# Part of a head's solve and output moved from the end of one head step into the levels of the next, in an 8-core linear-attention layer

## The chip, the cores and the metric

One Trainium2 chip, all 8 cores, each with two of the 16 sequences. The time is the device time of the slowest core in microseconds. PE is TensorE, DVE is VectorE, ACT is ScalarE, POOL is GpSimd, SP is SyncE.

## The reference

For x of shape 16 x 256 x 256: layer norm, then x plus a gated linear attention with 16 heads of 128 (a delta rule) plus a small feed-forward net with ternary weights. The attention, cut to what matters:

```python
q = short_conv(xn @ Wq, conv_q); k = short_conv(xn @ Wk, conv_k); v = short_conv(xn @ Wv, conv_v)
g = exp(-softplus(xn @ Wfa @ Wfb + dt_bias) * exp(A_log)); beta = sigmoid(xn @ Wb)
q = l2norm(q) * DK ** -0.5; k = l2norm(k)
def step(S, inp):
    qt, kt, vt, gt, bt = inp
    S = S * gt[..., None]
    pred = einsum('bhk,bhkv->bhv', kt, S)
    delta = (vt - pred) * bt[..., None]
    S = S + kt[..., None] * delta[:, :, None, :]
    return S, einsum('bhk,bhkv->bhv', qt, S)
o = o * rsqrt(mean(o * o) + EPS) * norm_w * sigmoid(xn @ Wga @ Wgb)
x + o @ Wo + ffn(xn)
```

## The kernel before

Each core holds 512 tokens (two sequences of 256, four chunks of 128) with the head's 128 channels on the partitions. The recurrence isn't stepped: the decayed products of keys with keys and with queries are built in eight levels (1, 2, 4, ... 128 tokens), each a set of matmuls on the keys KL and on the keys and queries KQ. Between two levels `up` multiplies KQ (DVE, L1169) and KL and the decays G (POOL, L1496 and L1504) by decays. From the levels' matrices a triangular matrix is inverted by doubling (`inv_m`, `inv_t`, for h = 2, 4, 8, 16, 32, then `inv_m64`, `inv_t64`), and then the head is solved.

The solve of a head, in order: `solve_0` (PE L525, first half of each sequence), `solve_x` (PE L532: what the first half does to the second), `cross` (DVE L1249: R = Vn - that), `solve_1` (PE L540, second half), `solve(…, 1)` (ACT L942: U scaled), `output` (PE L548 to L550, 12 matmuls into bank bS), `out_sq` (ACT L955: squares), `out_squares` (POOL L1514), `gate_out` (DVE L1256: OGr, which needs the gate sg), `out_norms` (PE L566, then DVE L1261: st), `scales` (POOL L1535: rr), `spread` (PE L573), `scale_out` (DVE L1266: OG). `head_out` (PE L719) is the output projection; all of it runs in the last head's step and after it.

The order is written out by hand, one list for each engine. Each engine runs its list strictly in order, and every instruction waits on semaphores. 16 head steps follow each other. Step `a` has five heads in flight: a itself (its levels), b = a-1 (its inverse and solve), c = a+1 (projections, convolutions, gate, level 1), d = a-2 (norm and scale of its output) and e = a+2 (its weights are split into a high and a low part, ACT L961 and POOL L1541). In a step PE does, for h in 2 to 32: `inv_m(b)`, the level of a, `inv_t(b)`, and between them dense work: the k, q and v projections of c (`three`, L368 to L370, three matmuls for each of two row blocks) and `gate2(b)` (L560). Then come `inv_m64(b)` (L508), `level64(a)` (L451), `inv_t64(b)` (L517), `level128(a)` (L459), `solve_0(b)`, `v_turn(a)` (L415), `key_norms(c)`, `diagonal(c)`, `solve_x(b)`, `level(c, 1)`, `solve_1(b)`, `proj_g(e)` and `output(b)`. I cut the steps at the first matmul of `v_turn`.

The DVE's list holds `first(c)` (L1139: KQ of level 1), three `conv` operations for each of k, q and v (L1133), `norms(c)` (L1150 to L1156), the masks (L1185, L1189, L1197, L1206) and the inverse's steps (L1224, L1228, L1232, L1239, L1242). ACT's list holds the taps of the convolutions (L812), the gate (L817 to L834) with a table load on either side (L801, L805), and copies out of PSUM (L878 and others). POOL's holds `small_cols` (L1483: sm, which `gate_parts` of ACT waits for), `scaled_masks` (L1527: mb), `gate_sum` (L1509) and `norms` (L1520). SP loads the weights of head u+2 (`load_w`) once `wh_lo` of the head before says that POOL has read the one buffer wraw, and the gate weights wgb behind them.

Bank bS is shared: `inv_t32` writes the Tx part into it, `output`, `out_norms` and `spread` use it too, so `inv_t32` waits for `og_ok` of the head before. The PSUM bank bM takes `inv_m`, `solve_0`, `solve_x` and `solve_1`.

Behind step 15 an epilogue runs the inverse and solve of head 15, with the output projections of the other heads between.

Of the kernel before, what the change touches and what calls it, by code (L numbers as in the profile page):

```python
# [90 lines left out]
def build(nc, x_d, wh_d, wgb_d, sm_d, wfg_d, wb_d, wo_d, nw_d, wup_d, wgt_d, wdn_d, const_d, out_d):  # L91

    ctx = ExitStack()
    with ctx:  # L94
# [44 lines left out]
        def free_slots(h0, n):  # L139
# [31 lines left out]
        qsq = [sb(f"qsq{p}", [P, TOK]) for p in range(2)]  # L171
# [47 lines left out]
            "POOL": ["wh_lo", "sm_ok", "g_sum", "os_ok", "kl2", "kl4", "kl8", "kl16", "kl32", "kl64", "kl128", "nh_ok",  # L219
# [54 lines left out]
        def older(eng, u, *names):  # L274

            for n in names:
                if u.n > 1:
                    eng.wait_ge(S[n], value(n, u.n - 2))

# [82 lines left out]
        def _(pe):  # L362
# [9 lines left out]
            def proj_g(u, p):  # L372

                now(pe, u, "wh_lo")
# [115 lines left out]
            def inv_t32(u):  # L490

                now(pe, u, "m32_ok", "s16_ok")
                if u.h == 0:
                    pe.wait_ge(S["res_ok"], 2)
                before(pe, u, "og_ok")
                for c, _, first_rows, second_rows in joins():
# [3 lines left out]
                    last = mm(bS[first_rows, c * SB:(c + 1) * SB], M[second_rows, c, :], whole, start=True, stop=True)  # L500
# [27 lines left out]
            def solve_x(u, p):  # L528

                now(pe, u, "u0_ok", "ax_ok")  # L530
                for b in range(NB):
                    last = mm(bM[:, (2 + b) * P:(3 + b) * P], AXc[p][:, b, 0:P], U[:, 2 * b, :],  # L532
                              start=True, stop=True)
                last.then_inc(S["x_mm"], 1)

            def solve_1(u):

                now(pe, u, "r_ok")
                for b in range(NB):
                    last = mm(bM[:, b * P:(b + 1) * P], Tx[:, 2 * b + 1, :], R[:, b, :], start=True, stop=True)  # L540
# [36 lines left out]
            def step(a, b, c, d, e, p):  # L577
# [12 lines left out]
                for h in INVERSE:  # L590
# [17 lines left out]
                    level_outputs(a.h, f"t{h}")  # L608
                if b:
# [14 lines left out]
                if b:  # L624
                    solve_x(b, 1 - p)
# [4 lines left out]
                if b:  # L630
                    solve_1(b)
# [3 lines left out]
                if b:  # L635
                    output(b, 1 - p)
# [132 lines left out]
            for h in INVERSE:  # L769
                inv_m32(b, 1) if h == 32 else inv_m(b, 1, h)  # L770
                if h == 2:
                    out_norms(d)
                if h == 4:
                    spread(d)
                outputs(INVERSE_OUTPUTS, f"m{h}")
# [894 lines left out]
```

## Time and profile before

| | |
|---|---|
| median of 2 runs | 575.71 us (570.42 and 581.01) |
| the profiled execution: its own time | 578.93 us |
| its span, slowest core (core 0) | 577.0 us; cores from 567.3 to 577.0 |
| granted TensorE clock, mean per core | 0.902 to 0.916 |
| prologue, up to the first `v_turn` | 86.7 us |
| 15 intervals between the 16 `v_turn` | 448.3 us |
| behind the last `v_turn` | 42.0 us |

The difference between the execution's own time and its span is 1.9 us. The profile shows one execution, on the slowest core. Engines can be busy side by side, so busy shares do not add up; a stretch is bound by the wait that ends last in it. A PE clock of 1.00 is 2.4 GHz, and 0.50 is 1.2 GHz; a stretch between them had part of each. A windows row gives the stretch, its length, the busy time of PE, PEld (weight loads), DVE, ACT and POOL with their instructions, the granted clock and the DMA.

### The profile page before, as it was taken

What the parts mean: (1) busy time and instruction counts of PE and PEld (TensorE: products, weight loads), DVE (VectorE), ACT (ScalarE), POOL (GpSimd) and SP (SyncE); (2) the same over time, 40 slices, a digit from 0 to 9 for tenths busy, and PEclk for the clock granted to TensorE, in tenths of its full rate; (3) what the DMA queues carried; (4) which work ended last, traced back from release to release, by engine and by line L of the source; (5) the groups of instructions that cost most, each with busy time, mean ns of one, the idle gap of its engine ahead of it and who ended that gap; (6) DMA issues with size and microseconds to landing.
All of it is one profiled execution on the core that took longest, in us unless ns stands there. A gap on an engine that the chain in (4) does not pass through costs nothing. (4 is left out here: it accounts for less than half of the span.)

```text
span 577.0 us, 25808 instructions; the slowest of 8 cores (567.3 to 577.0 us)
## 1 busy us (share of the span) xinstructions
PE 473.2 (82%) x10834; PEld 358.1 (62%) x10834; DVE 407.0 (71%) x966; ACT 340.0 (59%) x765; POOL 304.6 (53%) x422
## 2 busy tenths in 40 slices
PE   1865878797988887989896969888887979899996
PEld 1554775665756666667674747566565757577774
DVE  5998767777787977776668686677777676855122
ACT  2546656665776775767665666656666756632410
POOL 2166755555576665565665564646565556464101
PEclk9989879797999897979799897879797989999999
DMA  8710010101010101010101001010101000000001
GB/s 240 268 38 2 2 33 4 39 4 39 4 41 4 39 3 40 4 39 4 39 3 39 4 7 35 6 36 5 39 3 39 4 7 4 8 3 7 2 2 37
DMA packets 6450, 16.96 MB, mean 29 GB/s; under 512 B 960, under 2 KB 3264, under 8 KB 5824
## 3 DMA queue, kind: packets, MB, share of 16 engines
q1 hardware_dynamic: 6336, 15.32, 8.5%
q8 instruction: 87, 1.43, 1.0%
q14 instruction: 27, 0.22, 0.1%
HBM read 14.79 MB, written 0.52 MB: 27 GB/s over the span
## 5 line engine op out<-in xcount | busy, mean ns | idle before, releaser
L1133 DVE SCALAR_TENSOR_TENSOR acc<-bank,sm,acc 128x510 f32<-128x510 f32 x144 | 106.7, 741 | 29.0 <-ACT acc L812 27.8
L1496 POOL TENSOR_TENSOR G<-G 128x256 f32<-128x256 f32 (+2 forms) x96 | 57.9, 603 | 108.6 <-PE bank L434 50.1
L1169 DVE TENSOR_TENSOR KQ<-KQ,G 128x512 f32<-128x512 f32 (+1 forms) x112 | 95.0, 848 | 27.9 <-PE bank L451 13.6
L1504 POOL TENSOR_TENSOR KL<-KL,G 128x256 f32<-128x256 f32 x96 | 64.5, 672 | 32.0 <-PE bank L451 32.0
L878 ACT ACTIVATE M<-bank 128x128 f32<-128x128 f32 x80 | 21.9, 273 | 70.3 <-PE bank L468 55.7
L368 PE MATMUL bank<-xh,whi 128*128 128x512 f32 x96 | 49.1, 511 | 6.3 <-DVE acc L1133 6.3
L1514 POOL TENSOR_TENSOR osq<-osq,qsq 128x512 f32<-128x512 f32 x16 | 20.5, 1281 | 61.6 <-ACT osq L955 61.6
L468 PEld LDWEIGHTS bank<-Tm,L 32*32 32x32 f32 x2048 | 23.3, 107 | 32.9 <-issue 31.2
L942 ACT ACTIVATE U<-bank,b 128x128 f32<-128x128 f32 x64 | 20.0, 364 | 35.2 <-PE bank L540 18.0
L1527 POOL TENSOR_TENSOR mb<-cst,b2n 128x64 f32<-128x64 f32 x80 | 28.1, 367 | 22.8 <-DVE b2n L1156 22.8
L468 PE MATMUL bank<-Tm,L 32*32 32x32 f32 x2048 | 30.4, 195 | 11.1 <-DVE Tm L1224 8.1
L1541 POOL TENSOR_TENSOR wlo<-wraw,whi 128x896 fp32r<-128x896 f32 x16 | 35.1, 2191 | 7.4 <-ACT whi L961 7.4
L369 PE MATMUL bank<-xl,whi 128*128 128x512 f32 x96 | 38.6, 402 | 0.0
L370 PE MATMUL bank<-xh,wlo 128*128 128x512 f32 x96 | 38.5, 401 | 0.0
L479 PE MATMUL bank<-M,Tt 32*32 32x32 f32 x2048 | 31.2, 196 | 7.5 <-issue 6.9
L434 PE MATMUL bank<-KQ,KL 128*32 128x32 f32 x2048 | 31.4, 201 | 6.0 <-issue 5.6
L719 PE MATMUL bank<-wo,OG 128*128 128x256 f32 x128 | 34.9, 397 | 0.8 <-DVE OG L1266 0.8
L812 ACT ACTIVATE acc<-bank,sm 128x512 f32<-128x512 f32 x48 | 32.5, 678 | 4.5 <-issue 2.7
L1139 DVE TENSOR_TENSOR KQ<-kq,G 128x1024 f32<-128x1024 f32 x16 | 19.7, 1230 | 20.3 <-PE bank L459 20.3
L434 PEld LDWEIGHTS bank<-KQ,KL 128*32 128x32 f32 x2048 | 24.0, 113 | 16.1 <-issue 13.9
L459 PE MATMUL bank<-KQ,KL 128*128 128x256 f32 x64 | 29.1, 602 | 5.3 <-issue 3.0
L479 PEld LDWEIGHTS bank<-M,Tt 32*32 32x32 f32 x2048 | 24.1, 108 | 14.8 <-issue 10.8
(165 smaller groups left out, 1271.4 us busy)
## 6 DMA issues: line engine op xcount, KB each, us to landing
wraw<-wh_dram SPq DMA_DIRECT2D x16, 448.0 KB, 3.3
wo<-wo_dram SPq DMA_DIRECT2D x1, 2048.0 KB, 20.1
slots<-wup_dram SPq DMA_DIRECT2D x1, 1024.0 KB, 9.5
slots<-wgt_dram SPq DMA_DIRECT2D x1, 1024.0 KB, 12.3
slots<-wdn_dram SPq DMA_DIRECT2D x1, 1024.0 KB, 14.9
wgb<-wgb_dram SPq DMA_DIRECT2D x16, 64.0 KB, 1.8
xt<-x_dram SPq DMA_DIRECT2D x1, 512.0 KB, 5.0
out_dram<-xt SPq DMA_DIRECT2D x2, 256.0 KB, 2.0
```

The lines of the kernel that those rows point to most:

```text
L368: mm(bnk[:, :], whi[p][:, cols], hi, start=first, stop=False)
L369: mm(bnk[:, :], whi[p][:, cols], lo, start=False, stop=False)
L370: return mm(bnk[:, :], wlo[p][:, cols], hi, start=False, stop=last)
L434: last = mm(bnk[rows, c * SB:(c + 1) * SB].rearrange("p (k n h) -> p k n h", k=2, h=h), left[:, t0:t0 + SB], right, start=True, stop=True)
L468: last = mm(bM[rows, c * SB:(c + 1) * SB], L[p][rows, LEVELS.index(h), c, :], Tm[rows, c, :], start=True, stop=True)
L479: last = mm(bT[rows, c * SB:(c + 1) * SB], Tt[rows, c, :], M[rows, c, :], start=True, stop=True)
L719: last = mm(out_cols(out_bank, c), OG[:, u.h, c * P:(c + 1) * P], wo[:, u.h, :], start=(u.h == 0 and c % 2 == 0), stop=(u.h == HEADS - 1 a ...
L1133: STT(a, s, sm[:, c0 + 3 - j:c0 + 4 - j], a, ALU.mult, ALU.add).then_inc(S[f"cv{j}_{n}"], 1)
L1169: TT2(o, o, g, ALU.mult).then_inc(S[f"kq{2 * h}"], 1)
L1496: GT(G[2 * h][:, :].unsqueeze(2), g2[:, :, 0, :], g2[:, :, 1, :], ALU.mult)
L1504: GT(o, s, g, ALU.mult).then_inc(S[f"kl{2 * h}"], 1)
L1541: GT(wlo[p][:, :], wraw[:, :], whi[p][:, :].bitcast(F32), ALU.subtract).then_inc(S["wh_lo"], 1)
```

## The change

On all four engines, in every step that has a head d: `solve_x`, `cross`, `solve_1`, `solve(…, 1)`, `output`, `out_sq` and `gate_out` leave the end of the step where the head is b and run in the next one, where it is d: `solve_x` behind the first k projection and level 2, `solve_1` at h = 4, `output` at h = 8, `out_sq` on ACT behind `query_squares`, `gate_out` on DVE at h = 16, `out_squares` on POOL behind `up(a, 16)`. `out_norms` goes from h = 2 to behind h = 32, DVE's part of it behind `masks64`, `scales` on POOL behind `up(a, 64)`, `spread` from h = 4 to the step's end, `scale_out` to the end of DVE's step. `solve_x` and `solve_1` write bank bS and `inv_t32` writes bT. The wait on `og_ok` goes from `inv_t32` to `solve_x`. POOL's one subtraction of 896 columns becomes four, of 128, 256, 256 and 256 columns: two where the one was, one behind `scales`, one behind `scaled_masks(c, 0)`. Only the first signals `wf_lo`, for the gate projection; the last signals `wh_lo`, which the k projection and SP's next load wait for. The squared queries get a third buffer.

```diff
-        qsq = [sb(f"qsq{p}", [P, TOK]) for p in range(2)]
+        qsq = [sb(f"qsq{i}", [P, TOK]) for i in range(3)]
...
             def proj_g(u, p):
-                now(pe, u, "wh_lo")
+                now(pe, u, "wf_lo")
...
                 if t == 0:
+                    if n == "k":
+                        now(pe, u, "wh_lo")
...
                 now(pe, u, f"ev{h}", f"t{h // 2}_ok")
+                if h == 2:
+                    before(pe, u, "u0_ok")
...
                 now(pe, u, "m32_ok", "s16_ok")
-                if u.h == 0:
-                    pe.wait_ge(S["res_ok"], 2)
-                before(pe, u, "og_ok")
...
-                    last = mm(bS[first_rows, c * SB:(c + 1) * SB], M[second_rows, c, :], whole, start=True, stop=True)
+                    last = mm(bT[first_rows, (NC + c) * SB:(NC + c + 1) * SB], M[second_rows, c, :], whole, start=True, stop=True)
...
                 now(pe, u, "u0_ok", "ax_ok")
+                before(pe, u, "og_ok")
+                if u.h == 0:
+                    pe.wait_ge(S["res_ok"], 2)
                 for b in range(NB):
-                    last = mm(bM[:, (2 + b) * P:(3 + b) * P], AXc[p][:, b, 0:P], U[:, 2 * b, :],
+                    last = mm(bS[:, b * P:(b + 1) * P], AXc[p][:, b, 0:P], U[:, 2 * b, :],
...
                     level32(a) if h == 32 else level(a, h)
-                    if d and h == 2:
-                        out_norms(d)
                     if h > 2:
                         dense(fill[h][0])
+                    if d and h == 2:
+                        solve_x(d, p)
                     if d and h == 4:
-                        spread(d)
+                        solve_1(d)
+                    if d and h == 8:
+                        output(d, p)
...
+                if d:
+                    out_norms(d)
                 if b:
                     inv_m64(b, 1 - p)
...
                     diagonal(c)
-                if b:
-                    solve_x(b, 1 - p)
                 if c:
                     level(c, 1)
...
-                if b:
-                    solve_1(b)
+                if d:
+                    spread(d)
                 level_outputs(a.h, "u1")
                 if e:
                     proj_g(e, p)
-                if b:
-                    output(b, 1 - p)
... (ACT's step)
                 if b:
                     inv_m(b, 4)
+                if d:
+                    solve(d, p, 1)
                 if c and a.h > 0:
                     gate_exp(c)
                     gate_ln(c)
...
-                query_squares(a, p)
+                query_squares(a)
+                if d:
+                    out_sq(d)
...
                 v_norm(a, p)
-                if b:
-                    solve(b, 1 - p, 1)
                 queries(a, p)
                 if c:
                     odd_keys(c)
-                if b:
-                    out_sq(b)
... (DVE's step)
                     up(a, h)
-                    if h == 2 and d:
-                        out_norms(d)
                     if c:
                         between(fill[h][0])
                     if b:
                         inv_t32(b) if h == 32 else inv_t(b, h)
+                    if h == 2 and d:
+                        cross(d, p)
                     masks32(a, p) if h == 32 else masks(a, p, h)
                     spare(a.h, h)
-                    if h == 4 and d:
-                        scale_out(d)
+                    if h == 16 and d:
+                        gate_out(d)
...
                 masks64(a, p)
+                if d:
+                    out_norms(d)
...
-                if b:
-                    cross(b, 1 - p)
...
-                if b:
-                    gate_out(b)
+                if d:
+                    scale_out(d)
... (POOL's step)
                 scaled_masks(a, 1)
-                if d:
-                    scales(d)
...
                 up(a, 16)
                 spare(a.h, 16)
+                if d:
+                    out_squares(d)
                 output_weights(a)
                 up(a, 32)
                 spare(a.h, 32)
                 if e:
-                    split(e, p)
+                    split_gate(e, p)
+                    split_keys(p)
                 if c and a.h == 0:
                     gate_sum(c)
                 up(a, 64)
+                if d:
+                    scales(d)
+                if e:
+                    split_queries(p)
                 spare(a.h, 64)
                 if c:
                     up(c, 1)
                     scaled_masks(c, 0)
-                if b:
-                    out_squares(b, 1 - p)
+                if e:
+                    split_values(e, p)
```

In the epilogue head 14's `solve_x`, `solve_1` and `output` run at h = 2, 4 and 8, its `out_norms` behind h = 32 and its `spread` behind `solve_0(15)`.

## Rows read from the trace of the kernel before

**Rows 1.** The page: the span, the engines' busy time

```profile
span 577.0 us, 25808 instructions; the slowest of 8 cores (567.3 to 577.0 us)
...
PE 473.2 (82%) x10834; PEld 358.1 (62%) x10834; DVE 407.0 (71%) x966; ACT 340.0 (59%) x765; POOL 304.6 (53%) x422
```

**Rows 2.** Windows of steps 2, 8 and 13 (length; busy by engine; clock)

```profile
143.85:170.63 26.78, 23.16 (x656) 17.21 (x656) 21.54 (x57) 19.45 (x44) 17.34 (x26) 1.00 0.06 17
...
321.21:352.26 31.05, 25.95 (x656) 19.57 (x656) 22.91 (x57) 19.97 (x45) 17.65 (x26) 0.88 0.07 20
...
477.09:504.98 27.89, 24.75 (x656) 18.52 (x656) 21.42 (x57) 19.24 (x44) 15.07 (x25) 0.93 0.02 6
```

**Rows 3.** Waits of the whole span (us in total, times, longest us)

```profile
ACT grel L817 <- POOL sm L1483: 28.0, 15, 3.3
...
PE bank L508 <- DVE Tm L1239: 21.3, 11, 2.5
```

**Rows 4.** Timeline of the step with the longest such wait, at `up(a, 32)`

```profile
343.22 2.10 POOL L1541 TENSOR_TENSOR wlo<-wraw,whi 128x896 fp32r<-128x896 f32 x1
343.46 2.40 DVE L1169 TENSOR_TENSOR KQ<-KQ,G 128x512 f32<-128x512 f32 x1
...
345.89 0.28 DVE L1239 COPY Tm<-bank 32x128 f32<-32x128 f32 x1
...
346.43 1.08 PE L508 MATMUL bank<-Tm,LT 64*64 64x64 f32 x8 [2.28 <-DVE Tm L1239]
```

**Rows 5.** Windows of DVE's L1169 alone, around `up(a, 32)`: steps 4 and 6

```profile
220.00:224.00 4.00, 2.39 (x1) 0.83 0.13 21
...
281.00:283.00 2.00, 0.68 (x1) 0.50 0.16 41
```

**Rows 6.** Windows: the last third of the step of rows 4, and of a quiet step

```profile
164.60:170.63 6.03, 5.08 (x75) 3.77 (x70) 5.08 (x15) 4.68 (x13) 4.11 (x5) 1.00 0.19 50
...
342.08:352.26 10.18, 7.67 (x71) 6.05 (x66) 7.18 (x17) 5.37 (x15) 3.90 (x5) 0.67 0.17 53
```

**Rows 7.** Timeline of DVE and POOL in the quiet step, at its start

```profile
143.34 1.23 DVE L1139 TENSOR_TENSOR KQ<-kq,G 128x1024 f32<-128x1024 f32 x1 [1.55 <-PE bank L459]
...
145.00 0.84 POOL L1504 TENSOR_TENSOR KL<-kq,G 128x256 f32<-128x256 f32 x1
146.99 0.93 POOL L1527 TENSOR_TENSOR mb<-cst,b2n 128x64 f32<-128x64 f32 x2 [1.15 <-DVE b2n L1156]
150.15 1.28 POOL L1514 TENSOR_TENSOR osq<-osq,qsq 128x512 f32<-128x512 f32 x1 [2.23 <-ACT osq L955]
```

**Rows 8.** Timeline of PE in the quiet step: what is moved, by its starts

```profile
145.18 0.71 PE L532 MATMUL bank<-U,AX 128*128 128x128 f32 x4
145.82 0.46 PE L434 MATMUL bank<-KQ,kq 128*32 128x32 f32 x32
146.41 0.71 PE L540 MATMUL bank<-R,Tx 128*128 128x128 f32 x4
146.87 0.48 PE L368 MATMUL bank<-fh,whi 128*128 128x512 f32 x1
...
147.83 0.49 PE L548 MATMUL bank<-AQ,U 128*128 128x128 f32 x2
...
149.37 0.45 PE L468 MATMUL bank<-Tm,L 32*32 32x32 f32 x32
...
155.47 1.05 PE L573 MATMUL bank<-cst,rr 128*128 128x128 f32 x8
```

**Rows 9.** Windows: the DVE from `inv_t(b, 8)` to behind `up(a, 32)`, quiet step

```profile
160.02:166.50 6.48, 5.28 (x160) 3.25 (x159) 6.19 (x18) 4.72 (x9) 4.82 (x8) 1.00 0.06 16
```

**Rows 10.** Groups by line: `gate_out`, `scales`

```profile
L1256 DVE SCALAR_TENSOR_TENSOR OGr<-sg,bank 128x512 f32<-128x512 f32 x16 | 11.0, 688 | 18.8 <-ACT osq L955 18.8
...
L1535 POOL TENSOR_TENSOR rr<-st,cst 128x4 f32<-128x4 f32 x16 | 16.2, 1014 | 1.6 <-DVE st L1261 1.6
```

**Rows 11.** The page: DMA issues (queue, count, KB each, us to landing)

```profile
wraw<-wh_dram SPq DMA_DIRECT2D x16, 448.0 KB, 3.3
```

More of the change, by code:

```diff
@@ L218, in build @@
                       "og_ok"],
-            "POOL": ["wh_lo", "sm_ok", "g_sum", "os_ok", "kl2", "kl4", "kl8", "kl16", "kl32", "kl64", "kl128", "nh_ok",
+            "POOL": ["wf_lo", "wh_lo", "sm_ok", "g_sum", "os_ok", "kl2", "kl4", "kl8", "kl16", "kl32", "kl64", "kl128", "nh_ok",
                      "mb0", "mb1", "mb2", "wo_ok", "rr_ok"],
@@ L278, in older, with oldest @@
                     eng.wait_ge(S[n], value(n, u.n - 2))
+        def oldest(eng, u, *names):
+            for n in names:
+                if u.n > 2:
+                    eng.wait_ge(S[n], value(n, u.n - 3))
         def pipeline(step):
@@ L539, in solve_1 @@
                 for b in range(NB):
-                    last = mm(bM[:, b * P:(b + 1) * P], Tx[:, 2 * b + 1, :], R[:, b, :], start=True, stop=True)
+                    last = mm(bS[:, (2 + b) * P:(3 + b) * P], Tx[:, 2 * b + 1, :], R[:, b, :], start=True, stop=True)
                 last.then_inc(S["u1_mm"], 1)
@@ L770, in _ @@
                 inv_m32(b, 1) if h == 32 else inv_m(b, 1, h)
+                outputs(INVERSE_OUTPUTS, f"m{h}")
                 if h == 2:
-                    out_norms(d)
+                    solve_x(d, 0)
                 if h == 4:
-                    spread(d)
-                outputs(INVERSE_OUTPUTS, f"m{h}")
+                    solve_1(d)
+                if h == 8:
+                    output(d, 0)
                 inv_t32(b) if h == 32 else inv_t(b, h)
                 outputs(INVERSE_OUTPUTS, f"t{h}")
+            out_norms(d)
             inv_m64(b, 1)
@@ L782, in _ @@
             outputs(INVERSE_OUTPUTS, "u0")
+            spread(d)
             solve_x(b, 1)
@@ L941, in solve @@
                     c = 2 * b + part
-                    last = A(U[:, c, :], bM[:, b * P:(b + 1) * P], ACT.Copy, scale=b2[:, u.h, c:c + 1])
+                    src = bM[:, b * P:(b + 1) * P] if part == 0 else bS[:, (2 + b) * P:(3 + b) * P]
+                    last = A(U[:, c, :], src, ACT.Copy, scale=b2[:, u.h, c:c + 1])
                 last.then_inc(S[f"u{part}_ok"], 1)
@@ L1297, in step @@
                 masks64(a, p)
+                if d:
+                    out_norms(d)
                 spare(a.h, 64)
@@ L1460, in _ @@
             for h in INVERSE:
+                inv_t32(b) if h == 32 else inv_t(b, h)
                 if h == 2:
-                    out_norms(d)
-                inv_t32(b) if h == 32 else inv_t(b, h)
-                if h == 4:
-                    scale_out(d)
+                    cross(d, 0)
+                if h == 16:
+                    gate_out(d)
+            out_norms(d)
+            scale_out(d)
             cross(b, 1)
@@ L1509, in gate_sum, with out_squares @@
                 GT(gbuf[:, :], gbuf[:, :], grel[:, :], ALU.add).then_inc(S["g_sum"], 1)
-            def out_squares(u, p):
+            def out_squares(u):
                 now(gp, u, "osq_ok")
-                GT(osq[:, :], osq[:, :], qsq[p][:, :], ALU.add).then_inc(S["os_ok"], 1)
+                GT(osq[:, :], osq[:, :], qsq[u.h % 3][:, :], ALU.add).then_inc(S["os_ok"], 1)
             def norms(u):
@@ L1535, in scales, with split_part, split_gate, split_keys @@
                 GT(rr[:, :], st[:, :], const(K_NHALF, NC), ALU.pow).then_inc(S["rr_ok"], 1)
-            def split(u, p):
+            def split_part(p, w0, w1):
+                cols = slice(w0 * P, w1 * P)
+                return GT(wlo[p][:, cols], wraw[:, cols], whi[p][:, cols].bitcast(F32), ALU.subtract)
+            def split_gate(u, p):
                 now(gp, u, "wh_hi")
                 older(gp, u, "proj_v")
-                GT(wlo[p][:, :], wraw[:, :], whi[p][:, :].bitcast(F32), ALU.subtract).then_inc(S["wh_lo"], 1)
+                split_part(p, W_F, W_K).then_inc(S["wf_lo"], 1)
+            def split_keys(p):
+                split_part(p, W_K, W_Q)
+            def split_queries(p):
+                split_part(p, W_Q, W_V)
+            def split_values(u, p):
+                split_part(p, W_V, W_V + KT).then_inc(S["wh_lo"], 1)
+            def split(u, p):
+                split_gate(u, p)
+                split_keys(p)
+                split_queries(p)
+                split_values(u, p)
             def step(a, b, c, d, e, p):
@@ L1569, in step @@
                 up(a, 64)
+                if d:
+                    scales(d)
+                if e:
+                    split_queries(p)
                 spare(a.h, 64)
```

22 lines of the change are left out of this document (14 added, 8 removed).

## The prediction

> **What bounds the kernel now.** I read the page first, then the windows of the 12 full steps, the waits, and the timeline of two steps. The page [rows 1] says that PE is the busiest engine, 82% of 577.0 us; the rest is idle time, and part of the busy time is slow clock. The windows [rows 2] show how much is at stake. The 12 full steps run from 143.85 to 504.98, 30.1 us each. The quiet one, at clock 1.00, takes 26.78 us with PE busy for 23.16; the step at 321.21 takes 31.05 us at clock 0.88 with PE busy for 25.95. So a step has 23.2 us of PE work at full clock, some 3.6 to 5.1 us of gaps, and in most steps 3 us more from the clock.
>
> Where do the gaps end? In the waits [rows 3] one line stands out for PE: `inv_m64` (L508) waits 11 times for DVE's L1239, 21.3 us in all, up to 2.5 us. The timeline of one of these [rows 4] shows the cause one instruction earlier. DVE's `up(a, 32)` starts at 343.46, 0.24 us behind POOL's `wlo` subtraction, and takes 2.40 us; it ends 0.5 us after POOL's (345.32 against 345.86). In a step where the two don't meet it takes 0.68 us [rows 5]. POOL's 2.10 us instruction holds it up. On this core it happens in 6 of the 12 steps (steps 4, 7, 8, 9, 11 and 12; the row of step 4 and rows 4 are two of them). And it has a tail [rows 6]: the last third of that step has clock 0.67 and takes 10.18 us, that of the quiet step clock 1.00; both begin 20.8 us into the step, and it is 4.15 us longer. The wait, and then the halved clock in the serial part (`inv_m64` to `v_turn`), are the largest loss that one cause explains.
>
> By the Trainium skill, page "TensorE: Matmul & The Clock Gate", section "HAM oscillation", idle stretches that return in every pass of a loop make the clock fall again in every pass. The rows bear that out: 0.67 behind a PE gap of 2.28 us, 1.00 behind the quiet step.
>
> **The change, part by part.** All sums are against the profiled execution's own 578.93 us, 3.2 us above the shown median of 575.71.
>
> *A, POOL's subtraction in four.* 896 columns take 2.10 us [rows 4], 512 take 1.28 [rows 7], so a column costs 2.1 ns and an instruction 0.20 us. The parts are then 0.47, 0.74, 0.74 and 0.74 us, 2.7 in all: 0.6 us more POOL work in a step of which POOL is busy for 17 to 18 of 27 to 31 us [rows 2]. What `up(a, 32)` can meet is one part of up to 0.74 us, not 2.10, and by my walk it comes near the end of the second. The collision falls from 1.72 us (2.40 - 0.68) to between 0 and 0.74; I take 0.3, as both engines arrive there from the same level 32. Six steps give 6 x 1.4 = 8.5 us. This PE idle time can't go altogether: see C.
>
> *B, the clock behind it* [rows 6]. The six steps each lose about 10.18 - 6.03 = 4.15 us in their last third, of which the dependent gap is a part already counted. The slow clock there takes some 0.33 x 10.18 = 3.4 us. If it stays full in half of these steps, that is 3 x 3.4 = 10 us. Bounds: 0 (the clock falls at another gap of the same step) and 6 x 3.4 = 20 us. I take the half, because the step of rows 5 without a collision also ran at 0.50.
>
> *C, the moved work.* No matmul is added or removed. By starts in the quiet step [rows 8], what leaves PE's end of the step is `solve_x` 0.64 us, `solve_1` 0.46 and `output` 1.54 (147.83 to 149.37), 2.64 in all; `spread`, about 1.0, comes in. `inv_m(2)` can so start 1.6 us earlier. DVE's `cross` and `gate_out` go from there with the waits ahead of them. POOL no longer stands idle 2.23 us for `osq` [rows 7] with `small_cols` behind it, so sm, for which ACT waits 15 times for 28.0 us [rows 3], comes earlier by some 2 to 3 us and with it the whole line of gate, tap and convolutions. Each of the moved pieces lands where its partner engine has time to answer: `solve_x` and `solve_1` have a projection and a level between them.
>
> What is late next is the DVE. From `inv_t(b, 8)` to behind `up(a, 32)` it is busy 6.19 of 6.48 us [rows 9] even in the quiet step, and `gate_out`, 0.69 us [rows 10], goes into just this stretch. PE's `inv_m64` waits at its end. So of the 1.6 us by which the levels start earlier, 0.7 is given back, and a gap of about 1 us stays ahead of `inv_m64`, with `out_norms` in front of it. Behind it, `level128` no longer waits for a KL held up by POOL's subtraction. Bounds per step: 0 (all eaten by DVE and by POOL's queue) and 1.6 + 0.4; below 0 only if POOL's queue makes PE wait (R3). I take 0.7, nearest to 1.6 less the `gate_out`: 14 steps x 0.7 = 10 us.
>
> *POOL's queue.* `scales` (1.01 us [rows 10]) and `split_queries` now stand between `up(a, 64)` and `up(c, 1)`, and `split_values` behind the masks: 1.01 + 0.74 + 0.74 = 2.5 us on POOL where it had idle time, and only the last part signals `wh_lo`. Queued behind them are KL of level 2, `small_cols` and, on PE, the k projection. In the quiet step mb is done at 147.92, 4.1 us into the step [rows 7]. With the `scales` and queries part ahead (1.75 us, of which over 1 us was idle waiting for DVE) and the values part behind, `wh_lo` comes at some 4.2 to 5.0 us; PE wants it at about 4.1, behind `inv_m(2)`. That is a gap of 0.1 to 0.9 us, which my 0.7 in C already bears at its low end. SP's load of the next wraw starts then; ACT needs it some 7 us later, and a load took 3.3 us to land [rows 11], so nothing waits.
>
> By the Trainium skill, page "GPSIMD Engine Reference", section "Key points", GpSimd contends with DVE instructions that have two SBUF inputs. That speaks against one placement: `split_queries` lies beside DVE's `first(c)` (L1139, inputs kq and G), on the way to level 1. Where it starts first DVE pays up to its 0.74 us, 10 us over 14 steps; `first(c)` took 1.23 us here, and as `scales` runs until about then, the sum has 0 for it and the range the 10.
>
> *Buffers and banks.* Tx's part in bT, x and u1 in bS, three qsq: same instructions, no price. The wait of `solve_x` on `og_ok`: `scale_out` is DVE's last in the step, 0.68 us, done at about 5.2 us, when PE is at level 2; 0, at most 0.5 us a step.
>
> *Ends.* In the epilogue head 14's pieces lie between output projections; `solve_x(15)` waits for `scale_out(14)`, behind `scales` (1.01 us), `spread` and `scale_out`: some 0.8 us of gap against two small gaps saved. I take 0. POOL's 0.6 us more for the first heads is hidden by the prologue.
>
> Sum: 8.5 + 10 + 10 = 28.5 us off 578.93 = 550.4 us. Against the median that would be 547. I say 550.
>
> **The rivals.**
> *R1, the clock stays up.* Every full step becomes like the quiet one, less 0.7: 30.1 - 26.1 = 4.0 us for 12 steps, 48 us, so 531 us; also faster. For it: the quiet step shows it is possible. Against: a step without a collision ran at half clock in the same place too [rows 5].
> *R2, the gap only moves.* DVE's full stretch with `gate_out` in it keeps `inv_m64` late, the clock falls as often, and only A's 8.5 us are left, less 0.3 us a step in POOL's queue: 579 - 4 = 575 us, 572 by the median. For it: rows 9. Against: the DVE gets its inputs earlier.
> *R3, slower: the k projection waits for `wh_lo`.* Place: PE just behind `inv_m(2)`. If `wh_lo` comes over 5 us into the step, the gap is 1.1 us or more, in every one of 14 steps, and it makes a second place from which the clock falls. A fall costs 3.4 us. Price: 14 x 1.1 + 10 x 3.4 = 49 us against 28.5 gained, so 599 us. It decides from 2 us lost per step: a gap of 1.1 us and the clock fallen in a quarter of the steps more than now. For it: POOL runs strictly in order and has 2.5 us more ahead of `wh_lo`. Against: PE works at full clock and densely on either side of that place.
>
> **How the numbers follow.** Forecast (538 to 562): 0.53. R1: 0.15. R2: 0.19. R3: 0.13. Over 2% faster (below 564.2) holds the forecast and R1, and 0.02 of R2: 0.70. Within 2%, the rest of R2 and 0.01 of R3: 0.18. Slower by over 2%, the rest of R3: 0.12. Two percent is about what a measurement of this kernel can tell from no change. The range takes R1's side down to 528 and R2's up to 576; R3 is left out, with the extremes of the others.
>
> **What would show it.** Right: no L1169 above 1.5 us; the waits of L508 on L1239 without the 2.5 us ones, and near 1 us; ACT's wait for sm well below 28 us; the mean clock above 0.92; the step at 27 to 29 us. Wrong: a PE wait ahead of the k projection (L368) for POOL's `wh_lo` of over 0.5 us (R3); the mean clock unchanged, with the halved stretches in the same place (R2) or at the start of the step (R3); L1139 longer than 1.23 us (the port); a wait ahead of `solve_x` for `scale_out`; or a DVE idle ahead of `inv_t(b, 8)`, which would mean that `output` at h = 8 is the new late one.

## The result, and the profile after

The changed kernel takes 547.44 us (median of 11 runs, 546.17 to 554.64), the one before 578.14 (10 runs, 570.42 to 582.15): ratio 0.952, 95% interval 0.947 to 0.957. Forecast were 550.0, 528 to 576. In some executions the cores of one die run at a lower clock and the time is some per cent longer; ratios, intervals and all medians from here on are of the executions without this (547.1 us for the changed kernel, 9 runs).

The page of the profiled execution (its own time is 547.29 us): span, busy time, and the groups that answer to those of before.

```profile
span 545.5 us, 25885 instructions; the slowest of 8 cores (535.5 to 545.5 us)
...
PE 469.0 (86%) x10834; PEld 357.5 (66%) x10834; DVE 391.4 (72%) x966; ACT 337.4 (62%) x765; POOL 320.6 (59%) x470
...
L1189 DVE TENSOR_TENSOR KQ<-KQ,G 128x512 f32<-128x512 f32 (+1 forms) x112 | 83.8, 748 | 37.2 <-PE bank L442 22.4
...
L1562 POOL TENSOR_TENSOR wlo<-wraw,whi 128x128 fp32r<-128x128 f32 (+1 forms) x64 | 47.7, 758 | 7.5 <-ACT whi L976 7.5
```

PE does the same 10834 matmuls in 4 us less busy time and 31.5 us less span than in [rows 1], so what went is mostly idle time. POOL has 16 us more, in 48 more instructions: L1562 has 64, where one subtraction a head made 16. DVE has 16 us less with the same 966 instructions; `up`, now L1189, has no instruction above 1.34 us on this core, where the row of [rows 4] had 2.40.

Waits of the whole span, slowest core: us in total, times, longest.

```profile
POOL osq L1536 <- ACT osq L970: 23.8, 2, 14.1
...
PE bank L515 <- DVE Tm L1259: 11.5, 10, 1.5
...
ACT grel L831 <- POOL sm L1505: 11.3, 15, 3.3
...
PE bank L374 <- DVE acc L1153: 9.8, 16, 1.3
...
PEld bank L374 <- POOL wlo L1562: 8.4, 13, 1.0
```

Against [rows 3], ACT's wait for sm fell from 28.0 to 11.3 us, PE's wait ahead of `inv_m64` (now L515) from 21.3 to 11.5, its longest from 2.5 to 1.5. POOL's wait for `osq`, which stood in each step (2.23 us in [rows 7]), is left in 2 places. New is the last pair: the k projection (L374) now waits. (In the kernel before the projections waited too, L368 12 times for 6.3 us, but ahead of a v projection and never ahead of the k projection.)

The same moment as in [rows 4], in one of the later steps: start, length, engine, and idle before.

```profile
189.21 1.16 POOL L1562 TENSOR_TENSOR wlo<-wraw,whi 128x128 fp32r<-128x128 f32 x2
...
189.79 1.13 DVE L1189 TENSOR_TENSOR KQ<-KQ,G 128x512 f32<-128x512 f32 x1
190.94 0.28 DVE L1259 COPY Tm<-bank 32x128 f32<-32x128 f32 x1
...
191.49 0.65 PE L515 MATMUL bank<-Tm,LT 64*64 64x64 f32 x8 [1.40 <-DVE Tm L1259]
```

POOL's two parts end at 190.37, DVE's `up(a, 32)` at 190.92, 0.55 later: it is still held to the end of POOL's work, but this comes after 1.1 us instead of 2.1.

Windows of two steps, and of all 12 full steps (length; busy by engine; clock).

```profile
278.42:308.51 30.09, 26.81 (x656) 20.53 (x656) 21.49 (x57) 19.95 (x45) 19.27 (x29) 0.84 0.07 21
363.69:388.95 25.26, 22.85 (x657) 17.33 (x657) 21.40 (x57) 19.33 (x44) 17.59 (x28) 0.99 0.09 25
...
141.13:470.68 329.55, 299.48 (x7862) 225.76 (x7861) 259.07 (x673) 236.54 (x538) 224.22 (x334) 0.90 0.07 21
```

The 12 steps take 27.46 us each on this core. The step at clock 0.99 takes 25.26 where that of [rows 2], at 1.00, took 26.78: 1.5 us come without any help of the clock.

**The table to which the experiments refer.** It is worked out from the traces of all 8 cores, over the 12 full steps between the third and the fifteenth `v_turn`; values are us per step. "Gaps" are PE's idle time ahead of its matmuls, "lost" is the length of each stretch of lowered clock times (1 - granted clock), "falls" their number. "Work" is the step less both, and comes out the same, 22.2 to 22.9, in every kernel without added matmuls: a step is work, gaps and lost clock. "m64" and "k" are the gaps ahead of `inv_m64` and of the projections (nearly all of it ahead of one: the k projection in the changed kernel, a v projection in the kernel before). "Long" counts `up` instructions above 1.5 us among 672, with the longest. "Tail" is the time behind the last `v_turn`.

| kernel | median us (runs) | ratio, 95% interval | step | gaps | lost | falls | work | m64 | k | long | tail |
|---|---|---|---|---|---|---|---|---|---|---|---|
| before | 577.8, 576.7, 578.6 (6, 9, 8) | | 29.62 | 4.20 | 2.93 | 0.88 | 22.5 | 1.05 | 0.28 | 48, 2.40 | 42.1 |
| after | 547.1 (9) | 0.952 (0.947-0.957) | 27.29 | 2.82 | 2.03 | 0.69 | 22.4 | 0.91 | 0.60 | 0, 1.36 | 44.0 |
| e1 | 562.9 (5) | 0.975 (0.968-0.982) | 28.78 | 3.82 | 2.31 | 0.66 | 22.6 | 0.41 | 0.26 | 11, 1.78 | 42.2 |
| e2 | 553.5 (5) | 0.961 (0.953-0.968) | 27.83 | 3.42 | 1.48 | 0.54 | 22.9 | 0.49 | 0.24 | 7, 1.75 | 42.5 |
| e3 | 558.9 (4) | 0.970 (0.962-0.977) | 28.16 | 3.17 | 2.79 | 0.90 | 22.2 | 1.69 | 0.30 | 70, 2.56 | 43.3 |
| e4 | 567.7 (4) | 0.985 (0.977-0.993) | 28.72 | 3.76 | 2.65 | 1.04 | 22.3 | 0.98 | 1.48 | 0, 1.35 | 43.6 |
| e5 | 540.4 (4) | 0.936 (0.930-0.943) | 26.73 | 2.95 | 1.14 | 0.31 | 22.6 | 0.36 | 0.79 | 0, 1.36 | 43.6 |
| e7 | 540.1 (5) | 0.935 (0.930-0.941) | 26.81 | 2.26 | 2.19 | 0.71 | 22.4 | 1.05 | 0.02 | 0, 1.24 | 43.3 |
| e8 | 527.3 (6) | 0.917 (0.912-0.923) | 26.00 | 2.28 | 0.96 | 0.31 | 22.8 | 0.36 | 0.02 | 0, 1.16 | 41.5 |
| e6 | 542.6 (2) | 0.942 (0.934-0.950) | 27.03 | 2.55 | 0.85 | 0.18 | 23.6 | 0.20 | 0.86 | 0, 1.35 | 43.3 |
| e9 | 561.9 (6) | 0.973 (0.968-0.978) | 28.29 | 3.49 | 1.17 | 0.51 | 23.6 | 0.42 | 0.28 | 40, 2.42 | 42.9 |
| e10 | 532.9 (4) | 0.924 (0.916-0.931) | 26.15 | 1.91 | 0.35 | 0.17 | 23.9 | 0.01 | 0.01 | 0, 1.17 | 42.8 |

The row of e10 is the mean of six cores: on cores 4 and 5 of its profile the clock stood at 0.81 for some 137 us, all before 188 us (mean 0.904 and 0.909 there, 0.962 to 0.971 on the others), a level that no other profile here shows.

So a step lost 2.33 us: 1.38 of gaps and 0.90 of clock. Over the whole span (means over the cores) 29.5 us went: the 12 steps give 27.9, the two steps ahead of them 4.2, the prologue 0.4, and the end takes back 3.1 (1.2 in the last interval, 1.9 in the tail).

The gaps by place, before and after: ahead of `inv_m` for h = 2 to 16 0.81 and 0.01; of `out_norms` 0.38 and 0.0; of `inv_t` 0.62 and 0.41; of `inv_m64` 1.05 and 0.91; of `level128` 0.26 and 0.14; of the levels 0.30 and 0.43; of the projections 0.28 and 0.60.

### The profile page after: what moved, and what is told of

Same layout as the page of the kernel before. It is cut to its first block and busy times, and to the rows that moved or that the text cites. A ratio compares the mean times of both kernels' runs of the same rounds, so it can differ in the third digit from the quotient of the medians.

```text
span 545.5 us, 25885 instructions; the slowest of 8 cores (535.5 to 545.5 us)
## 1 busy us (share of the span) xinstructions
PE 469.0 (86%) x10834; PEld 357.5 (66%) x10834; DVE 391.4 (72%) x966; ACT 337.4 (62%) x765; POOL 320.6 (59%) x470
## 3 DMA queue, kind: packets, MB, share of 16 engines
q8 instruction: 87, 1.43, 1.1%
## 5 line engine op out<-in xcount | busy, mean ns | idle before, releaser
L1518 POOL TENSOR_TENSOR G<-G 128x256 f32<-128x256 f32 (+2 forms) x96 | 67.0, 698 | 83.6 <-PE bank L442 70.8
L1189 DVE TENSOR_TENSOR KQ<-KQ,G 128x512 f32<-128x512 f32 (+1 forms) x112 | 83.8, 748 | 37.2 <-PE bank L442 22.4
L1526 POOL TENSOR_TENSOR KL<-KL,G 128x256 f32<-128x256 f32 x96 | 65.9, 687 | 36.3 <-PE bank L459 36.3
L374 PE MATMUL bank<-xh,whi 128*128 128x512 f32 x96 | 49.2, 512 | 9.8 <-DVE acc L1153 9.8
L1562 POOL TENSOR_TENSOR wlo<-wraw,whi 128x128 fp32r<-128x128 f32 (+1 forms) x64 | 47.7, 758 | 7.5 <-ACT whi L976 7.5
L1244 DVE TENSOR_TENSOR Tm<-bank,Tm 128x64 f32<-128x64 f32 x64 | 14.1, 220 | 40.9 <-PE bank L489 40.9
L1549 POOL TENSOR_TENSOR mb<-cst,b2n 128x64 f32<-128x64 f32 x80 | 33.9, 439 | 8.7 <-DVE b2n L1176 8.7
L442 PEld LDWEIGHTS bank<-KQ,KL 128*32 128x32 f32 x2048 | 23.6, 113 | 16.1 <-issue 14.1
```

The lines of the kernel that those rows point to most:

```text
L374: mm(bnk[:, :], whi[p][:, cols], hi, start=first, stop=False)
L442: last = mm(bnk[rows, c * SB:(c + 1) * SB].rearrange("p (k n h) -> p k n h", k=2, h=h), left[:, t0:t0 + SB], right, start=True, stop=True)
L1189: TT2(o, o, g, ALU.mult).then_inc(S[f"kq{2 * h}"], 1)
L1518: GT(G[2 * h][:, :].unsqueeze(2), g2[:, :, 0, :], g2[:, :, 1, :], ALU.mult)
L1526: GT(o, s, g, ALU.mult).then_inc(S[f"kl{2 * h}"], 1)
L1562: return GT(wlo[p][:, cols], wraw[:, cols], whi[p][:, cols].bitcast(F32), ALU.subtract)
```

## The experiments

Ratios are against the kernel before, run beside each (medians 577.8 for e1 to e4, 576.7 for e5 to e8, 578.6 for e9 and e10). e1, e2 and e9 are edits of the kernel before, the others of the changed one.

### e1: the four parts alone, at the old place

```diff
-                GT(wlo[p][:, :], wraw[:, :], whi[p][:, :].bitcast(F32), ALU.subtract).then_inc(S["wh_lo"], 1)
+                for w0, w1 in ((W_F, W_K), (W_K, W_Q), (W_Q, W_V), (W_V, W_V + KT)):
+                    cols = slice(w0 * P, w1 * P)
+                    last = GT(wlo[p][:, cols], wraw[:, cols], whi[p][:, cols].bitcast(F32), ALU.subtract)
+                last.then_inc(S["wh_lo"], 1)
```

> The kernel before with POOL's one subtraction cut into the four parts, back to back at its old place; nothing else moves. Theory (POOL's 2.1 us instruction holds up DVE's up(a, 32)): L1169 no longer takes 2.4 us, at most about 1.4; the 2.3 to 2.5 us waits of inv_m64 go; 6 of 12 steps gain up to 1.7 us, less what the longer POOL work (2.7 against 2.1 us) takes from KL ahead of level128: 565 to 573 us against 578. Rival (the whole gain is the moved solve, the collision costs nothing that matters): 577 to 580 us. Rival (the parts meet DVE four times in place of once): L1169 still over 2 us, 578 to 584 us.

562.9 us, 15 less than before beside it, a little below the range expected. Nothing moved, and the gap ahead of `inv_m64` falls from 1.05 to 0.41 us. Where DVE meets the parts (core 4):

```profile
332.31 2.95 POOL L1543 TENSOR_TENSOR wlo<-wraw,whi 128x128 fp32r<-128x128 f32 x4
332.56 0.76 DVE L1169 TENSOR_TENSOR KQ<-KQ,G 128x512 f32<-128x512 f32 x1
```

The four parts run back to back for 2.95 us, and DVE, which starts 0.25 us behind them, takes 0.76 us, where beside the one subtraction it took 2.40. It is held only to the end of the part under which it began, the first one (0.46 us); the next part doesn't take the hold over. That is why even four parts back to back are worth so much. `up` is still above 1.5 us 11 times, up to 1.78 where at most 1.4 was expected, and each time beside another POOL instruction, `gate_sum` (L1509):

```profile
179.30 1.28 POOL L1509 TENSOR_TENSOR gbuf<-gbuf,grel 128x512 f32<-128x512 f32 x1
179.45 1.67 DVE L1169 TENSOR_TENSOR KQ<-KQ,G 128x512 f32<-128x512 f32 x1
```

DVE ends at 181.12, 0.54 us behind the end of L1509. What the parts in place cost is seen ahead of `level128`, which waits for a KL behind them: 0.50 us a step instead of 0.26.

### e2: the four parts alone, spread as in the change

```diff
                 if e:
-                    split(e, p)
+                    split_gate(e, p)
+                    split_keys(p)
...
                 up(a, 64)
+                if e:
+                    split_queries(p)
...
                     scaled_masks(c, 0)
+                if e:
+                    split_values(e, p)
```

(with `wf_lo` and `wh_lo` as in the change.)

> The kernel before with the four parts at the places the change gives them, solve and output unmoved: one half of the change alone. Theory: term A and part of B of the prediction, 8 to 18 us: 560 to 570 us, and better than the parts in place by 1 to 5 us because KL of level128 is free of them. Rival (the moved solve is what shortens the step, POOL's parts only allow it): 574 to 580 us.

553.5 us, 24 less than before and better than the 560 to 570 expected: the parts alone give four fifths of what the whole change does. Two waits of it, slowest core:

```profile
ACT grel L819 <- POOL sm L1485: 28.0, 15, 3.3
...
PE bank L510 <- DVE Tm L1241: 5.2, 8, 0.8
```

ACT's wait for sm is the 28.0 us of [rows 3] to the digit, though the time fell by 4%: the gain did not come by way of this wait. The gaps of a step fell by 0.78 and the clock's part by 1.45 us. e1 and e2 have nearly the same gap ahead of `inv_m64` (0.41, 0.49) and intervals that just meet. Spread, the parts leave 0.20 us ahead of `level128` instead of 0.50, 4 us over 14 steps, as expected; and the clock loses 0.83 us a step less, for which no run shows the cause.

### e3: the move alone, one subtraction

```diff
-                    split_gate(e, p)
-                    split_keys(p)
+                    split(e, p)
...
-                if e:
-                    split_queries(p)
...
-                if e:
-                    split_values(e, p)
```

(`split` is the one subtraction of 896 columns, and `proj_g` waits for its `wh_lo`.)

> The changed kernel with POOL's subtraction as one instruction at its old place: the other half alone (the moved solve, output and norms). Theory: term C and part of B remain, but up(a, 32) meets the 2.1 us instruction again in a third or more of the steps and the clock falls behind it: 556 to 568 us. If the two halves simply add, this and the parts alone together make the 31 us of the change. Rival (the collision is a matter of phase and the moved work shifts DVE and POOL out of it): 547 to 551 us, no L1189 over 1.5 us.

558.9 us: 19 less than before, 12 more than the change. The step shown above of the changed kernel, here (core 6):

```profile
189.32 2.08 POOL L1561 TENSOR_TENSOR wlo<-wraw,whi 128x896 fp32r<-128x896 f32 x1
...
189.89 2.06 DVE L1187 TENSOR_TENSOR KQ<-KQ,G 128x512 f32<-128x512 f32 x1
191.98 0.28 DVE L1257 COPY Tm<-bank 32x128 f32<-32x128 f32 x1
...
192.52 0.65 PE L513 MATMUL bank<-Tm,LT 64*64 64x64 f32 x8 [2.34 <-DVE Tm L1257]
```

Both start some 0.1 us later than there. What differs is the length of POOL's instruction, 2.08 against 1.16, and with it PE's gap, 0.94 us longer. The collision occurs in 70 of 96 steps, twice as often as before (35; 12 of the other 13 long `up` of its row stand beside L1509): the move alone made it more frequent, and the gap ahead of `inv_m64` grew to 1.69. That the move had shifted the phase of the two engines so that they miss each other, parts or none, falls with this.

The parts alone give 24 us and the move alone 19, together 43, and the change 31 (577.8 to 547.1; 28 by the ratio 0.952). They don't add: beside e2 the changed kernel has 0.42 us more ahead of `inv_m64` and 0.55 more of lost clock a step, 14 us in 14 steps.

### e4: the values' part behind the next step's first level

```diff
                     small_cols(c)
+                if c and a.h > 0:
+                    split_values(c, 1 - p)
...
                     scaled_masks(c, 0)
-                if e:
-                    split_values(e, p)
```

> The changed kernel with the last of the four parts, and so wh_lo, behind small_cols of the next step: the k projection then waits for it, by some 1.1 us more than now (now it starts about 5.0 us into the step and waits 0.57 us for cv3_v). The rival R3 of the prediction priced: by its sum 14 x 1.1 = 15 us and up to 10 falls of the clock at 3.4 us more, 562 to 597 us. Rival (PE's lists have slack behind the projection: the levels and the DVE set the pace there): 547 to 553 us.

567.7 us, 21 more than the changed kernel. The wait, slowest core:

```profile
PE bank L374 <- POOL wlo L1562: 22.4, 14, 2.1
```

The gap ahead of the projections is 1.48 us a step instead of 0.60, and the falls of the clock go from 0.69 to 1.04: 0.9 us of gaps and 0.6 of clock, 1.43 us a step. The third rival's mechanism exists, then, at 21 of the 49 us of its price: the gap is even longer than its 1.1 us, but the clock's part is 0.6 us a step and not the 2.4 that ten falls at 3.4 us would make. The change doesn't reach it.

### e5: `gate_out` earlier on DVE

```diff
                     spare(a.h, h)
-                    if h == 16 and d:
-                        gate_out(d)
...
                         between(fill[h][1])
+                    if h == 8 and d:
+                        gate_out(d)
```

> The changed kernel with DVE's gate_out (0.68 us) moved from h = 16, in the stretch where DVE has no idle time and inv_m64 waits 0.91 us per step at its end, to the place ahead of up(a, 16), where DVE idles 0.51 us per step. Theory (gate_out in the full stretch is what keeps inv_m64 late): inv_m64's wait falls to 0.4 to 0.6 us per step, 14 x 0.4 = 6 us and some falls of the clock less: 536 to 544 us against 547. Rival (PE would only wait elsewhere, for inv_t32 or for v1's operands): 546 to 549 us.

540.4 us, 6.7 less than the changed kernel. The gap ahead of `inv_m64` falls from 0.91 to 0.36, but 0.33 of it comes back ahead of `inv_m32`; the sum of the gaps is even a little larger (2.95 against 2.82). What pays is the clock: 0.31 falls a step instead of 0.69, 0.89 us less lost.

### e7: the k projection freed of both its waits

```diff
                 if c:
-                    norms(c)
-                    up(c, 1)
                     conv(c, "v", 2)
                     conv(c, "v", 3)
+                    norms(c)
+                    up(c, 1)
...
                     up(c, 1)
-                    scaled_masks(c, 0)
                 if e:
                     split_values(e, p)
+                if c:
+                    scaled_masks(c, 0)
```

> The changed kernel with DVE's last two v convolutions ahead of norms and up(c, 1), and POOL's values part ahead of scaled_masks(c, 0): the opposite of the run with the values part late. The k projection waits 0.57 us per step for cv3_v now; it should wait for nothing. Theory (every us of that wait is on the path, as the 20 us that 1.0 us more per step cost suggest): 14 x 0.57 = 8 us less, 536 to 542 us. Rival (level 2 and masks(a, 1), which now get kq2 and mb later, take it back): 545 to 550 us.

540.1 us, 7.0 less than the changed kernel; the gap is 0.02 instead of 0.60. The clock's part doesn't move (2.19 against 2.03), nor does `inv_m64` (1.05). Which of the two waits it was is read from the changed kernel's timeline, in the step from 196.22:

```profile
199.16 1.52 DVE L1153 SCALAR_TENSOR_TENSOR acc<-bank,sm,acc 128x508 f32<-128x508 f32 x2
...
199.61 0.73 POOL L1562 TENSOR_TENSOR wlo<-wraw,whi 128x256 fp32r<-128x256 f32 x1
...
200.01 0.45 PE L478 MATMUL bank<-Tm,L 32*32 32x32 f32 x32
...
200.79 0.19 PEld L374 LDWEIGHTS bank<-xh,whi 128*128 128x128 f32 x1 [0.45 <-POOL wlo L1562]
200.82 0.47 PE L374 MATMUL bank<-xh,whi 128*128 128x512 f32 x1 [0.36 <-DVE acc L1153]
```

POOL's part is done at 200.34, 4.1 us into the step; DVE's second v convolution at 200.68, 4.5 us into it; PE is free at 200.46. DVE comes last, and POOL 0.3 us ahead of it. So it is in every one of the 94 steps (of 96, all cores) in which PE waits here. With DVE's convolution out of the way, POOL's part alone would leave 0.14 us a step of the 0.57 (an estimate from the ends in the trace); e7 moved both and doesn't show it.

### e8: e5 and e7 together, and the end mended

```diff
                     gate_sum(c)
+                if e:
+                    split_queries(p)
                 up(a, 64)
                 if d:
                     scales(d)
-                if e:
-                    split_queries(p)
...
-            out_norms(d)
+                if h == 16:
+                    out_norms(d)
             inv_m64(b, 1)
             outputs(INVERSE_OUTPUTS, "m64")
+            spread(d)
...
-                if h == 16:
-                    gate2(b)
+            gate2(b)
```

(with the edits of e5 and e7. The last two hunks are the epilogue's on PE and ACT; on DVE `gate_out` stands there at h = 8 and `out_norms` at h = 16.)

> The changed kernel with gate_out early, the k projection freed, the queries part ahead of up(a, 64), and in the epilogue head 14's out_norms behind inv_t(16) and its spread ahead of inv_t64, so that solve_x(15) doesn't wait 0.87 us for scale_out. If the gains are separate waits on one path: 6 + 8 + 1 to 2 us and fewer falls of the clock, 528 to 536 us. If they share one wait (DVE's full stretch), no better than the best of them alone, 538 to 543 us.

527.3 us, 20 less than the changed kernel and 8% less than before: the best version of the study. Its page and the wait:

```profile
span 525.4 us, 25885 instructions; the slowest of 8 cores (514.3 to 525.4 us)
...
PE 453.8 (86%) x10834; PEld 346.4 (66%) x10834; DVE 389.4 (74%) x966; ACT 337.6 (64%) x765; POOL 321.8 (61%) x470
...
PE bank L515 <- DVE Tm L1259: 5.8, 11, 0.8
```

The two gains add here (6.7 and 7.0), 2.5 us are the tail (44.0 to 41.5), and 3 to 4 are not told apart. What is late next is spread out: the levels, `inv_t` and `inv_m32` have 0.5 us each.

### e6, e9, e10: matmuls that only keep PE busy

```diff
                     out_norms(d)
+                    for _ in range(6):
+                        mm(bM[:, 2 * P:4 * P], xh[:, 0, 0:P], xh[:, 1, 0:2 * P], start=True, stop=True)
```

Their product is overwritten and used by nothing. e6 is the changed kernel with these six; e9 is the kernel before with the same six ahead of `inv_m64`; e10 is e8 with four ahead of `inv_m32` and three there.

> The changed kernel with six matmuls of 128x256 without use (into a part of bank bM that nothing reads) between out_norms and inv_m64, where PE waits 0.91 us per step. They compute nothing of the output. Theory (the clock falls because PE idles there, and the fall is what costs): PE is idle 0.6 us less per step without any work coming earlier, falls of the clock in the last quarter of the step become rarer, 3.4 us each: 535 to 545 us. Rival (the clock falls for other gaps, those of PE's own issue among them; the filler only adds work where the wait is short): 547 to 553 us.

> The kernel before with the six matmuls without use ahead of inv_m64, so its waits and collisions stay and only PE's idle time there is filled. It prices the clock by itself: before lost 2.93 us per step to the clock in the 12 full steps, and the same filler in the changed kernel brought 1.2 of 2.0 us back while its step got only 0.26 us shorter. Term B as the prediction had it (a fall behind this gap costs 3.4 us of time): most falls of these steps go and 15 to 25 us with them, 553 to 563 us. Rival (a fall in the serial part costs only part of what the clock loses, as other engines are then the late ones): 568 to 577 us.

> The kernel with all four moves together plus seven matmuls without use, four ahead of inv_m32 (PE waits 0.48 us there per step) and three ahead of inv_m64 (0.36 us). If the 0.96 us per step that the clock still loses is on the path: 515 to 523 us against 527. If the filler's own time and the other engines take it back: 525 to 531 us.

e6: 542.6 us from two runs (540.5 and 544.8), 4 to 5 less than the changed kernel and with intervals that meet; e9: 561.9, 17 less than before beside it, as expected; e10: 532.9 (530.6 to 538.3), 6 more than e8 and above both of its expectations, though the two intervals meet. The clock goes up each time (lost 2.03 to 0.85, 2.93 to 1.17, 0.96 to 0.35), and the time follows in e9 alone. The windows of e6's 12 steps, all instructions and then the added ones alone:

```profile
137.07:465.99 328.92, 300.07 (x7934) 225.77 (x7933) 262.37 (x673) 236.06 (x540) 223.44 (x335) 0.94 0.07 21
...
137.07:465.99 328.92, 13.33 (x72) 10.51 (x72) 0.94 0.07 21
```

72 matmuls are busy for 13.33 us, 1.11 us a step, and "work" in the table rises by 1.2 us in e6 and 1.1 in e9 and e10. So in e6 1.2 us go into added work, of which the gaps hid 0.27, against 1.18 of clock given back: 0.26 us a step are left. In e9 1.76 of clock and 0.71 of gaps against 1.14. In e10 0.61 and 0.37 against 1.13, a loss of 0.15 us a step. By this account a us of lost clock is a us of time; the added matmuls have a price of their own, which pays only where more than that is lost. For e8 it doesn't.

## Why the prediction was right, and where its steps missed

The time and the sign were right (550.0 against 547.4), and so was the outline: 28.5 us in three terms against 31 measured (28 by the ratio). Term by term:

**A, the four parts.** The mechanism holds: e1 has the effect with nothing moved, and e3, with everything moved and one subtraction, brings the collision back in 70 steps. The sizes: no L1189 is above 1.5 us, as said; what the collision still takes is 1.13 less 0.69, 0.44 us, where 0.3 was taken. A and B together, 18.5, are to be held against e1 and e2, which gave 15 and 24.

By the Trainium skill, page "GPSIMD Engine Reference", section "Key points", GpSimd contends with DVE instructions that have two SBUF inputs; the rows of e1, e3 and the changed kernel agree (1.67, 2.06 and 1.13 us against 0.69).

**The wait ahead of `inv_m64`.** The prediction said that a gap of about 1 us stays there because `gate_out` goes into DVE's full stretch. It is 0.91, and e5 shows the reason: with `gate_out` elsewhere it is 0.36. So this placement gave back most of A's gap, which the move alone would have raised to 1.69.

**B, the clock.** 10 us were taken, from bounds of 0 and 20. The table has 0.90 us a step, 12.6 over 14 steps (an estimate: 12 of them were measured). The reason given, half of six falls saved, was rough: the falls went from 0.88 to 0.69 a step, 2.3 in 12 steps, and the changed kernel still has 0.84 in the step at 278.42. The mean clock above 0.92, which was to show B right, came about on 6 of 8 cores; the slowest has 0.909.

```profile
core 0: 545.5 us, clock 0.909
...
core 5: 536.4 us, clock 0.942
```

By the Trainium skill, page "TensorE: Matmul & The Clock Gate", section "HAM oscillation", idle that recurs in every pass of a loop, where each stretch is long enough, lowers the clock in every pass. Going by it, filling a recurring gap should end most falls, and in e6 it did: 0.69 to 0.18 a step. By the rule alone the 1.18 us of clock would be gained; the step of e6 is shorter by 0.26, as the fill has its own price.

**C, the moved work.** The size was too small, and this is the step that missed. It took 0.7 us a step from the starts of PE's moved pieces, less `gate_out`. Moving matmuls from the end of the step gains nothing by itself: work is 22.5 before and 22.4 after. What went is two waits that the sum didn't name: PE ahead of `inv_m` (0.81 to 0.01 us a step) and ahead of `out_norms`, which had waited for POOL's `osq` (0.38 to 0.0). Two rows of the kernel before and, behind them, those of the changed one:

```profile
PE bank L468 <- DVE Tm L1224: 8.1, 14, 0.9
PE bank L566 <- POOL osq L1514: 6.9, 15, 1.2
...
PE bank L478 <- DVE Tm L1244: 0.4, 1, 0.4
PE bank L576 <- POOL osq L1536: 1.2, 1, 1.2
```

The gaps ahead of `inv_m` stood at h = 8 and 16 (0.45 and 0.36 us a step), and `solve_1` and `output` now run just ahead of these two places: the moved matmuls fill time in which PE had waited for DVE's answer. That it is the move and not the parts is shown by e3 (0.03 us left there) and e2 (0.68). Against them stand 0.32 more ahead of the projections and 0.13 of the levels. In all the gaps fell by 1.38 us, 19 us over 14 steps, which is to be held against A and C together, 18.5: close, but as a sum of other terms. The move alone (e3) is worth 19 us instead of 10, the parts alone (e2) 24 instead of 18.5, and the two overlap by 12 us, at `inv_m64` and in the clock. That the sum met the result so closely is luck: the underrated terms and the missing overlap were of one size.

**POOL's queue.** `wh_lo` was put at 4.2 to 5.0 us into the step and came at 3.8 to 4.6, PE's gap at 0.1 to 0.9 and came at 0.60. But the releaser was wrong: DVE's v convolution, which stands behind `norms(c)` and `up(c, 1)`, ends last (14 to 16 waits, 8.5 to 10.8 us in all, on each core). It reads the bank that the k projection writes. Looking at POOL alone, the prediction did not ask when the projection's other condition, `cv3_v`, would come. e7's 7.0 us is what both waits cost together, and the forecast had them inside its 0.7.

**ACT's wait for sm** fell far below 28 us, as said, but e2 shows that it needn't fall for the time to fall. It was no sign of the gain.

**`split_queries` beside `first(c)`.** 0 of up to 10 us was taken, and this group says so:

```profile
L1159 DVE TENSOR_TENSOR KQ<-kq,G 128x1024 f32<-128x1024 f32 x16 | 19.6, 1225 | 15.4 <-PE bank L467 15.3
```

1.225 us is the 1.23 of [rows 7]. The two do meet, and POOL pays, as DVE's instruction begins first:

```profile
222.26 1.23 DVE L1159 TENSOR_TENSOR KQ<-kq,G 128x1024 f32<-128x1024 f32 x1 [0.25 <-PE bank L467]
...
222.54 1.54 POOL L1562 TENSOR_TENSOR wlo<-wraw,whi 128x256 fp32r<-128x256 f32 x1
```

A part of 256 columns took 1.54 us here instead of 0.73, and so did 39 of the 128 of all cores. The prediction counted only what DVE would lose. POOL's 0.5 to 1.0 us of idle time behind the part hides some of it, not all: on core 0 `wh_lo` comes at 4.50 us into these steps and at 4.0 to 4.4 into the others. e8 moved this part away, with other things, and none is longer than 0.91 us there.

**Ends.** Taken at 0, they cost 1.9 us in the tail and 1.2 in the last interval. The gap ahead of `solve_x(15)` was foreseen at 0.8 us; it is the second of these rows. The first was not: ACT does `gate2` of head 15 ahead of the copy that `inv_t32` needs.

```profile
522.26 0.21 PE L506 MATMUL bank<-M,Tx 32*32 32x32 f32 x1 [0.73 <-ACT M L892]
...
530.21 0.68 PE L542 MATMUL bank<-U,AX 128*128 128x128 f32 x4 [0.87 <-DVE OG L1286]
```

e8 takes both away with the rest.

**The rivals.** R1 (the clock stays up) fell: 2.03 us a step are still lost. R2 (the gap only moves) was right about `inv_m64` and wrong about the rest of the step. R3's wait exists, as e4 shows, 21 us dear, but isn't reached.

**Left open:** why the clock falls less in e2 than in e1; what each half of e7 gives alone; and what makes the clock fall at the particular steps at which it still falls in e8.

## What to carry to other kernels

Write a step as work, gaps and lost clock, and list the gaps by place before and after: a move of instructions pays only through gaps that it closes, so name those in the forecast. A long POOL instruction that a two-input DVE instruction can run into is worth cutting up even at the same place, since a hold lasts to the end of one instruction (0.76 us instead of 2.40 in e1); a moved instruction belongs into idle time of the engine that receives it, not into its fullest stretch. Of an instruction that waits for two things ask when both come.

## What the runs showed of the hardware that was not expected

- DVE's hold by POOL follows one rule in all the rows shown: DVE's instruction ends 0.54 to 0.55 us behind the end of the POOL instruction under which it began, whether that was 0.15, 0.24, 0.25 or 0.57 us behind its start (lengths 1.67, 2.40 in [rows 4], 0.76, 2.06), and a subtraction that begins during the hold (the second part in e1) doesn't lengthen it.
- Not every POOL instruction holds DVE: 55 `up` of 512 columns that began during an L1520 (`nh<-ssk,cst`, 128x4) in the kernel before took 0.67 to 0.69 us, as when alone.
- The hold goes both ways: where DVE's two-input instruction begins first, POOL's takes longer, 1.54 us for 0.73.
- The clock fell though no PE gap in the 12 steps of the changed kernel is above 2.0 us (all cores), and e5, with slightly more gap in all than the changed kernel but the one ahead of `inv_m64` in two places (0.36 there and 0.47 ahead of `inv_m32` instead of 0.91 and 0.14, means of a step), has less than half its falls (0.31 against 0.69 a step).
- Idle PE time filled with matmuls that nobody needs raised the clock of the best kernel (lost 0.96 to 0.35 us a step) and made its step 0.15 us longer.
